# A graph network's message pass: the engine that issues the stores of rows

### What is the reference?

```python
N, E, F = 6250, 200000, 64
total = concatenate([atom_fea[dst], atom_fea[src], edge_fea], axis=1)
total = _batchnorm(total @ fc_w.T + fc_b, bn1_w, bn1_b)      # over all edges, 128 columns
gate, core = split(total, 2, axis=1)
messages = sigmoid(gate) * softplus(core)                    # E x 64
aggr = segment_sum(messages, dst, num_segments=N)            # dst is sorted
aggr = _batchnorm(aggr, bn2_w, bn2_b)
return softplus(atom_fea + aggr)
```

### Which lines change?

The store of a block's rows leaves ScalarE's program and enters SyncE's. There it waits for ScalarE's copy of the same block (`s_rev`), and it stands behind the loads that SyncE issues in the same place of the next turn: after the loads and masks at u = 0 the stores of blocks 0 and 1 of the turn before, after those at u = 2 the stores of 2 and 3. The last turn's four stores follow the loop.

```diff
+            def rows_store(i, u):
+
+                s_rev.done(sp, MSG, i, u)
+                sp.dma_start(runs1_d.rearrange("(h n) c -> h n c", h=2)[:, bass.ds(blk(i, u) * BLK, BLK), :]
+                             .rearrange("h (p j) c -> p h (j c)", j=J),
+                             obuf_f[:, u * BLK:(u + 1) * BLK].rearrange("p (h q) -> p h q", h=2)).then_inc(s_out.sems[u], 16)
...
                         for u in range(U):
                             if p == MSG:
                                 if u % 2 == 0:
                                     attr_load(p, i, u)
                                     attr_load(p, i, u + 1)
                                     mask_load(p, i, u)
+                                rows_store(i - 1, u)
...
+                if p == MSG:
+                    for u in range(U):
+                        rows_store(IT - 1, u)
...
                 A(to.rearrange("p (h j c) -> p j h c", h=2, j=J), pt[:, 0, :].rearrange("p (j h c) -> p j h c", j=J, h=2), ACT.Copy)\
                     .then_inc(s_rev.sems[u], 1)
-                s_rev.done(act, MSG, i, u)
-                act.dma_start(runs1_d.rearrange("(h n) c -> h n c", h=2)[:, bass.ds(blk(i, u) * BLK, BLK), :]
-                              .rearrange("h (p j) c -> p h (j c)", j=J),
-                              to.rearrange("p (h q) -> p h q", h=2)).then_inc(s_out.sems[u], 16)
```

### What did one profiled run look like?

One profiled execution on the slowest core, in us unless ns is written; L12 is line 12 of the kernel. 1 busy time (PEld: TensorE's weight loads), 2 busy tenths in 40 slices (PEclk: granted clock), 3 DMA queues, 4 the chain that ended last, 5 costly groups with the idle time before them and its releaser, 6 DMA issues.

```text
span 10768.9 us, 124090 instructions
## 1 busy us (share of the span) xinstructions
PE 5555.5 (52%) x33901; PEld 4489.6 (42%) x33999; DVE 6624.7 (62%) x9196; ACT 2252.0 (21%) x3204; POOL 6998.2 (65%) x7048
## 2 busy tenths in 40 slices
PE   4566666457777566666654433333333433333333
PEld 3444444357777454545432213333333333333333
DVE  6777777888831455555568865555555555555556
ACT  1111111146620011111138841111111111111111
POOL 6777777523411777777765546777777577777774
PEclk8877777678989788888865555666556665555556
DMA  8777777423466677777756634555555345555552
GB/s 180 197 196 194 200 193 197 121 114 153 165 242 270 209 231 240 233 239 234 238 196 203 201 112 104 123 126 124 126 124 125 82 119 124 125 124 126 124 126 69
DMA packets 2332510, 1784.10 MB, mean 166 GB/s; under 512 B 1805237, under 2 KB 1977018, under 8 KB 2322746
## 3 DMA queue, kind: packets, MB, share of 16 engines
q1 hardware_dynamic: 759943, 879.12, 24.9%
q10 hardware_dynamic: 1356944, 617.91, 21.0%
q0 software_dynamic: 215456, 284.72, 11.5%
HBM read 921.34 MB, written 861.11 MB: 166 GB/s over the span
## 4 chain that ended last, share of the span: by engine, by line
POOL 54%; issue 22%; DVE 8%; DMA 6%; PE 4%; ACT 4%; SPq 1%; ACTq 1%; POOLq 0%; DVEq 0%
POOL arena L592 51%; DMA arena<-near_d,dlo 2%; ACT arena L1103 2%; DMA feat<-adj_d 2%; PE ph L914 2%; POOL feat L684 2%; DVE obuf L1881 1%; POOL sum_d L625 1%; ACT obuf L1073 1%; DMA arena<-in_x_dram,idx_src 1%; ACTq L1076 1%; DVE neg L1881 1%; ACT arena L1105 1%; ACT arena L1109 1%; PE pn L898 0%
## 5 line engine op out<-in xcount | busy, mean ns | idle before, releaser
L592 POOL DMA_INDIRECT arena<-table_d,idx_src x3136 | 2960.2, 944 | 1122.1 <-issue 955.0
L756 PE MATMUL pn<-work,wblk 128*128 128x128 f32 x3136 | 1049.5, 438 | 2387.7 <-DMA arena<-table_d,idx_src 2387.7
L756 PEld LDWEIGHTS pn<-work,wblk 128*128 128x128 f32 x3136 | 837.8, 327 | 2526.7 <-issue 1841.6
L592 POOL DMA_INDIRECT arena<-in_x_dram,idx_src x1568 | 1494.8, 953 | 514.7 <-issue 470.7
L592 POOL DMA_INDIRECT arena<-tsrc_d,idx_src x1568 | 1480.4, 944 | 477.7 <-issue 477.7
L1365 DVE TENSOR_SCALAR idx_src<-src_all 128x8 int32 (+1 forms) x784 | 142.8, 183 | 2320.7 <-PE pn L757 1590.6
L757 PE MATMUL pn<-ident,arena 128*128 128x128 f32 x4704 | 1373.5, 391 | 0.0
L757 PEld LDWEIGHTS pn<-ident,arena 128*128 128x128 f32 x4704 | 1174.8, 306 | 0.0
L1463 DVE STREAM_TRANSPOSE arena<-work 128x512 f32<-128x512 f32 x1568 | 990.8, 679 | 98.4 <-DVE work L1424 98.4
L1424 DVE TENSOR_TENSOR_SCAN work<-keep,work,pn 128x512 f32<-128x512 bf16 x588 | 752.5, 1280 | 247.1 <-PE ph L769 202.5
L746 PE MATMUL pn<-work,weT 128*128 128x512 f32 x784 | 549.3, 790 | 667.9 <-DMA arena<-tsrc_d,idx_src 638.8
(11 more groups left out here) (402 smaller groups left out, 11149.6 us busy)
## 6 DMA issues: line engine op xcount, KB each, us to landing
runs_d<-arena ACTq DMA_DIRECT2D x2352, 192.0 KB
adj_d<-feat SPq DMA_DIRECT2D x37, 3136.0 KB, 10.7
feat<-adj_d SPq DMA_DIRECT2D x37, 3136.0 KB, 11.0
seed_d<-nothing SPq DMA_DIRECT2D x392, 256.0 KB
arena<-seed_d SPq DMA_DIRECT2D x392, 256.0 KB, 7.0
attr<-in_edge_attr_dram SPq DMA_DIRECT2D x392, 256.0 KB
feat<-total_d SPq DMA_DIRECT2D x196, 512.0 KB
keep<-keep_d SPq DMA_DIRECT2D x588, 128.0 KB
```

Of the source, the lines that this page charges most:

```text
L592: g.indirect_dma_start(out=to, out_offset=None, in_=table, in_offset=bass.IndirectOffsetOnAxis(ap=idx, axis=0))\
L756: mm(to, wblk[:, PNA.index(p), j, :], feat_to[u], start=True, stop=False, skip_group_check=True)
```

### How fast was the old version?

| what | value |
|---|---|
| time, median of 3 runs | 10762.31 us (10761.59 to 10765.0) |
| the profiled execution | 10770.62 us, span 10768.9 us |
| share of the span busy: PE, DVE, ACT, POOL | 52%, 62%, 21%, 65% |
| first and last affine of the message pass start at | 5570.2 and 6323.1 us |
| busy in 5700 to 5900 us: PE, DVE, ACT, POOL | 83.80, 175.94, 160.99, 109.70 us of 200 |
| the same stretch: granted TensorE clock, DMA share | 0.50, 0.61 |
| stores of rows in 5700 to 6000 us | 77, of 256 KB each |
| loads of totals in 5700 to 6000 us | 78, of 512 KB each |

### What was predicted before the run?

ScalarE and VectorE bound the message pass at 3.90 us a block; a two-block loop of about 10.0 us makes it 5.0, 1.1 us more over some 195 blocks: 215 us more, 10975 us, range 10880 to 11060.

### Did it help?

New time over old: 1.0179, so slower.

The changed kernel takes 10956.69 us (median of 4 runs, 10950.32 to 10962.92), the kernel before 10763.65 us beside it. The ratio is 1.0179, with a 95% interval of 1.0161 to 1.0196: 193 us slower. The profiled execution spans 10961.2 us.

What follows compares the result with a forecast made beforehand.

Steps and rivals of the forecast that it cites:

- The loads are late by more than their slack: In the message pass, SyncE's loads of b+5 and b+6 leave about 5.3 us later, against 3.1 us of slack.
- A delay alone would be paid once; here it is paid in every pair, because it closes a loop: Message pass: from cap of b+3 through copy, store, loads and affine to cap of b+5, about 5.0 us a block.
- The sum: Message pass, from one cap to the cap two blocks on: 9.4 to 10.6 us, about 10.0, or 5.0 a block.
- Cap to the copy's end: Message pass: from VectorE's cap through Exp and Ln to the end of ScalarE's copy, 3.35 us.
- Landing: Message pass: SyncE's issued loads of totals take 3.7 to 4.2 us to land for GpSimd's affine.
- From the copy's end to the loads' issue: On SyncE: wait, store issue and load issue take about 0.75 us, with the turn's branch 0.9.
- The affine's two halves: GpSimd's affine on one block before VectorE's cap: 1.6 us (median 0.79 each) to 2.1 us.
- The other side: Message pass: loads still in time, 0.65 us freed on ScalarE, VectorE paces near 3.7 us a block, 10725 us; faster 0.06.

### Why was the prediction right?

The prediction was 10975 us, in a range of 10880 to 11060; measured were 10956.69 us, 193 us more than before where 215 were forecast. The main cause of the outcome is the place of a wait: SyncE takes its instructions in order, and each pair of loads now stands behind a store that waits for ScalarE's copy of its rows (in one pair the copy ends at 5806.78 us, the store leaves at 5806.96 and the loads only at 5807.56). With the stores on SyncE but one pair of loads later, the kernel took 10722.8 us; with the stores on ScalarE as before and only the wait, with a transfer of 256 bytes, added to SyncE, 10961.1 us, against 10774.0 us for the kernel before in the same runs.

- *The loads are late by more than their slack.* Right. The prediction gave the loads 3.1 us of slack and a delay of about 5.3 us. VectorE's wait for the affine in the pass rose from 6.3 to 264.4 us, and in the kernel with the stores one pair later it is 8.1 us.
- *A delay alone would be paid once; here it is paid in every pair, because it closes a loop.* Right. The loop runs cap of one block, Exp and Ln, copy, store, loads, affine, cap two blocks on. With the stores set back by a single block the loop spans three blocks: by the changed kernel's length of 9.85 us that is an estimate of 3.3 us a block, less than the 3.66 us that this kernel takes, and its time was 10730.6 us.
- *The sum.* Near, but two of its terms were mis-sized. The loop was put at 9.4 to 10.6 us, about 10.0; over the 30 pairs from 5700 to 6000 us of the changed kernel it takes 9.85 us in the mean (9.31 to 10.26). Cap to the copy's end was exact: 3.36 us for 3.35. Landing, from the loads' issue to the affine's start, was put at 3.7 to 4.2 and is 3.88 us in the mean (3.45 to 4.53). From the copy's end to the loads' issue the prediction took 0.75 to 0.9, which was too little: it is 0.78 us within a turn and 1.35 us across its end, 1.07 in the mean. The affine's two halves were put at 1.6 to 2.1, which was too much: they take 1.55 us (5801.87 to 5803.42), while VectorE stands idle beside them. Set against the middle of each range these two misses are some 0.25 and 0.3 us and run against each other; that they nearly cancel is luck. By blocks the loop is 4.93 us for the forecast 5.0, and 1.03 us above the 3.90 of before; times 196 blocks it is some 200 us, and 193 were measured.
- *The other side.* Had the loads been in time because they land much faster behind a store in the same queue, the store's issue off ScalarE was to give near 3.7 us a block and 10725 us, 37 us less than the kernel before. That condition did not hold: landing took 3.88 us in the mean, and 3.83 in the kernel before. The price came near, as the kernel with the stores one pair later shows, where the loads are in time for another reason: it does 83 blocks in 300 us, 3.61 us each, and was 51 us faster than the kernel before beside it. That its 10722.8 us lie so close to 10725 is partly chance, as the kernel before took 10774.0 us in those runs and not 10762. Of the 0.66 us that the issue took from ScalarE between copy and gate (5805.93 to 5806.59 in the kernel before), 51 us / 196 = 0.26 us a block were won: in 5700 to 6000 us ScalarE now waits 40.2 us over 83 blocks for VectorE's cap, 0.48 us each, which it did not before.

The Trainium skill, "DMA: Bandwidth & Descriptors", section "Issuing engines are not separate DMA queues", says that issuing from several engines saves only the sequencer's time for the issue. The runs agree: with the wait in the same place, the kernel with one issuer took 10956.7 us and the one with two 10961.1 us, and with two the loads landed no sooner (4.08 us in the mean, against 3.88 with the stores on SyncE). What decided was the wait that the issuer carries.

### What carries over to other kernels?

Before a transfer moves to another engine's program, write down what it waits for and what stands behind it there: an engine that issues in order hands every wait on to all that follows. Then look for a loop from the wait through the delayed work and back, and divide its length by the steps that it spans; here 9.85 us over two blocks cost 193 us, and with the wait set back by one block the loss was gone. A transfer that is moved for the issuer's time should stand behind the work that is needed first, and be set back until its wait has long been met.

### What did the runs show of the hardware?

GpSimd's affine and VectorE's operations on two inputs took longer where the two engines overlap more. In the kernel before, in 5700 to 6000 us, line 601 is the affine and line 1440 a VectorE operation on two inputs:

```profile
L601 POOL TENSOR_SCALAR arena<-feat,bnsc,bnbi 128x512 f32<-128x512 f32 x153 | 164.4, 1088 | 132.6 <-DMA feat<-total_d 132.6
...
L1440 DVE TENSOR_TENSOR work<-arena 128x512 f32<-128x512 f32 x77 | 65.2, 846 | 24.6 <-ACT arena L1105 24.6
```

The same two in the changed kernel, where they overlap less:

```profile
L612 POOL TENSOR_SCALAR arena<-feat,bnsc,bnbi 128x512 f32<-128x512 f32 x123 | 108.9, 898 | 196.0 <-DMA feat<-total_d 196.0
...
L1447 DVE TENSOR_TENSOR work<-arena 128x512 f32<-128x512 f32 x61 | 42.2, 692 | 12.5 <-ACT arena L1112 10.8
```

The mean affine fell from 1088 to 898 ns and the VectorE operation from 846 to 692, while VectorE's cap, which has one input, hardly changed (697 and 690 ns). Within one group of four affines of the changed kernel, the first two take 1.53 us while VectorE waits for them, and the whole group 3.55, so the last two take 2.02 beside VectorE's work. The Trainium skill, "GPSIMD Engine Reference", section "Key points", says that GpSimd shares its SBUF interfaces with VectorE and contends with instructions that have two SBUF inputs; these numbers agree with that. No run here took the sharing away by itself. The end of a turn of SyncE's hardware loop cost 0.57 us more between a store and the loads (1.35 us against 0.78), in every second pair; with the wait alone it was 0.56 us (1.17 against 0.61).
